# A shorter threshold search in step one, and eight sparse products beside the first search instead of four

## What was changed

In step 0 the search starts from 11 octaves (2^-11 of the row's sum up to the sum) instead of 15, with the same three coarse rounds and four fine rounds instead of five. The last bracket is 11/2^7 = 0.086 octaves wide; before it was 15/2^8 = 0.059. The flag for a lost row no longer has its shorter second search on the candidates: a flagged pair goes through all 20 rounds on whole rows. Eight spreads stand ahead of the first flips instead of four; the pairs 0 to 7 then bring 2, 1, 1, 1, 1, 1, 1, 0 further ones (before 2, 2, 2, 2, 2, 1, 1, 0), and use 3, 2, 2, 2, 2, 2, 2, 1 of those turned (before 4, 2, 2, 2, 2, 2, 1, 1).

```diff
+FIRST_RANGE = 11.0
+FIRST_RATIO = [2.0 ** (FIRST_RANGE / 2 ** (k + 1)) for k in range(STEPS)]
+FIRST_END = 2.0 ** -FIRST_RANGE
 COARSE = (3, 4)
-FINE = (8, 8)
+FINE = (7, 8)
...
-TURNED = 4
-SIDE_FIRST = (4, 4)
-SIDES = ((2, 2, 2, 2, 2, 1, 1, 0), (2, 1, 2, 1, 2, 2, 2, 0))
+TURNED = 8
+SIDE_FIRST = (8, 4)
+USES = (3, 2, 2, 2, 2, 2, 2, 1)
+SIDES = ((2, 1, 1, 1, 1, 1, 1, 0), (2, 1, 2, 1, 2, 2, 2, 0))
...
-            delayed = [("use_spread", t) for t in summed]
+            SUMMED.append(turned[:USES[a // 2]])
+            delayed, turned = [("use_spread", t) for t in SUMMED[-1]], turned[USES[a // 2]:] + [t for _, t in now]
...
                 body = staggered(now[:1] + mixes + now[1:])
-                tasks += body[:2] + delayed[:2] + body[2:4] + delayed[2:] + body[4:]
+                if len(now) > 1:
+                    tasks += body[:2] + delayed[:2] + body[2:4] + delayed[2:] + body[4:]
+                else:
+                    tasks += body[:5] + delayed[:1] + body[5:7] + delayed[1:] + body[7:]
...
-                            done.on(nc.vector.scalar_tensor_tensor(out=lost[:, two], in0=eighth[:, two],
-                                                                   scalar=RATIO[FINE[step]] * MARGIN, in1=th[:, two],
-                                                                   op0=ALU.mult, op1=ALU.is_ge))
                             link(nc.vector.tensor_scalar(out=hi[:, two], in0=th[:, two],
-                                                         scalar1=RATIO[FINE[step]] * MARGIN, scalar2=None,
+                                                         scalar1=FIRST_RATIO[FINE[step]] * MARGIN, scalar2=None,
                                                          op0=ALU.mult))
...
-                            if step:
-
-                                dve.wait_ge(vec_done, max(junk_free))
-                                whole_rows(i)
-                            else:
-                                bisect(i, FINE[step], lambda t: junk2[:, t % 2, :], lambda t: cand[:, t % 2, :])
-                                take(i, eighth)
-                                with dve.If(any_lost > 1):
-
-                                    dve.wait_ge(vec_done, max(junk_free))
-                                    whole_rows(i)
+                            dve.wait_ge(vec_done, max(junk_free))
+                            whole_rows(i)
```

More of the change, by code:

```diff
@@ L56 @@
 FIRST_EARLY = (2, 1)
-LIFTS_BEFORE = ({"mix": 1, "turn_mix": 1, "spread": 1, "use_mix": 1}, {"mix": 1, "odd_mix": 2, "second": 3})
+LIFTS_BEFORE = ({"mix": 1, "odd_mix": 1, "turn_mix": 1, "spread": 1, "use_mix": 1}, {"mix": 1, "odd_mix": 2, "second": 3})
 PLACES = ((0, 0, 6), (0, 0, 8))
@@ L90, in order_of_step @@
     first, side = side[:SIDE_FIRST[step]], side[SIDE_FIRST[step]:]
-    summed = [t for _, t in first]
+    turned = [t for _, t in first]
     first = staggered(first) if step == 0 else first
@@ L117, in order_of_step @@
                 body = staggered(now[:1] + mixes + now[1:])
-                tasks += body[:2] + delayed[:2] + body[2:4] + delayed[2:] + body[4:]
+                if len(now) > 1:
+                    tasks += body[:2] + delayed[:2] + body[2:4] + delayed[2:] + body[4:]
+                else:
+                    tasks += body[:5] + delayed[:1] + body[5:7] + delayed[1:] + body[7:]
             if a == NT - 4:
                 tasks += [("next_gk", q) for q in range(NQ - 1)]
-            SUMMED.append(summed)
-            summed = [t for _, t in now]
         else:
             tasks += now[:1] + mixes + now[1:]
-    assert not side
+    assert not side and (step or not turned)
     return tasks
@@ L143, in scalar_order @@
     for kind, t in order:
-        name = "odd_" + kind if step and kind == "mix" and t % 2 else kind
+        name = "odd_" + kind if kind == "mix" and t % 2 else kind
         if name in LIFTS_BEFORE[step] and (step, kind, t) not in HOSTED:
@@ L726, in _ @@
                             done.on(copy(aim[:, two], Zs[:, two], 2 * P_NUC))
-                            moved = done.on(copy(nth[:, two], Zs[:, two], -LOW_END * RATIO[0]))
+                            moved = done.on(copy(nth[:, two], Zs[:, two], -FIRST_END * FIRST_RATIO[0]))
                         if kind == "lift":
@@ L740, in _ @@
                             k = task[2]
-                            up = RATIO[k + 1]
-                            down = up / RATIO[k]
+                            up = FIRST_RATIO[k + 1]
+                            down = up / FIRST_RATIO[k]
                             if step == 0:
@@ L1226, in _, with bisect @@
                 tables = done.on(nc.vector.memset(downs[:, k:k + 1], up / RATIO[k]))
-            def bisect(i, first, unread, rows_of):
+            def bisect(i, unread, rows_of):
                 two = slice(2 * i, 2 * i + 2)
-                with dve.Fori(first, STEPS, 1) as k:
+                with dve.Fori(0, STEPS, 1) as k:
                     dve.sem_clear(slow_done)
@@ L1271, in whole_rows @@
                 dve.wait_ge(slow_done, 2)
-                bisect(i, 0, lambda t: junk[:, t % 2, :], lambda t: E[:, t % SLOTS, :])
+                bisect(i, lambda t: junk[:, t % 2, :], lambda t: E[:, t % SLOTS, :])
                 take(i, lost)
@@ L1302, in _ @@
                                                         op0=ALU.mult))
-                        start, factor = Zs, LOW_END * RATIO[0]
+                        start, factor = Zs, FIRST_END * FIRST_RATIO[0]
                         if step:
@@ L1332, in _ @@
                         k = unit[2]
-                        up = RATIO[k + 1] if k + 1 < STEPS else 1.0
-                        down = up / RATIO[k]
+                        up = FIRST_RATIO[k + 1]
+                        down = up / FIRST_RATIO[k]
                         dve.wait_ge(vec_done, compared[i])
@@ L1389, in _ @@
                                 upper = done.on(nc.vector.tensor_scalar(out=hi[:, two], in0=th[:, two],
-                                                                        scalar1=RATIO[coarse] * MARGIN, scalar2=None,
+                                                                        scalar1=FIRST_RATIO[coarse] * MARGIN, scalar2=None,
                                                                         op0=ALU.mult))
@@ L1480, in _ @@
                         dve.wait_ge(vec_done, max(junk2_free))
-                        if step:
[L1484 to L1489, removed]
-                        else:
[L1491 to L1494, removed]
+                        done.on(nc.vector.tensor_tensor(out=lost[:, two], in0=eighth[:, two], in1=cut[:, two],
+                                                        op=ALU.is_gt))
+                        link(nc.vector.scalar_tensor_tensor(out=low[:, two], in0=Ms[:, two], scalar=MARGIN,
+                                                            in1=Ts[:, two], op0=ALU.mult, op1=ALU.is_lt))
+                        link(nc.vector.tensor_tensor(out=lost[:, two], in0=lost[:, two], in1=low[:, two],
+                                                     op=ALU.max))
                         dve.wait_ge(vec_done, done.n)
@@ L1504, in _ @@
                         dve.wait_ge(vec_done, any_set)
-                        any_lost = dve.value_load(lost_any[:], min_val=0, max_val=2)
+                        any_lost = dve.value_load(lost_any[:], min_val=0, max_val=1)
                         with dve.If(any_lost > 0):
                             dve.wait_ge(vec_done, max(cut_set, *junk2_free))
-                            if step:
-                                dve.wait_ge(vec_done, max(junk_free))
-                                whole_rows(i)
-                            else:
-                                bisect(i, FINE[step], lambda t: junk2[:, t % 2, :], lambda t: cand[:, t % 2, :])
-                                take(i, eighth)
-                                with dve.If(any_lost > 1):
-                                    dve.wait_ge(vec_done, max(junk_free))
-                                    whole_rows(i)
+                            dve.wait_ge(vec_done, max(junk_free))
+                            whole_rows(i)
                     if kind == "rowsum":
```

## What the kernel has to compute

```python
h = jnp.maximum(_layernorm(x, axis=-1), 0.0)
x = x + _L0_gnn_ref(h, adj, ...)            # attention over adj, not touched
h = jnp.maximum(_layernorm(x, axis=-1), 0.0)
x = x + _L1_gnn_ref(h, adj, ...)

# _L1_gnn_ref, N = 2048, P_NUC = 0.9, STEPS = 2
S = S + jnp.eye(n, dtype=X.dtype)
Rf = S / jnp.clip(S.sum(axis=1, keepdims=True), 1e-12)
Rb = S / jnp.clip(S.sum(axis=0), 1e-12)[:, None]
Xf, Xb, Xa = (X, X, X)
Z = jnp.zeros_like(X)
for s in range(STEPS):
    # softmax of the logits of a row, cut to the fewest largest
    # entries that reach 0.9 of its sum
    A = _adj_from_feats(Xa, W1, W2, W3)
    Xf = Rf @ Xf
    Xb = Rb @ Xb
    Xa = A @ Xa
    Z = Z + (Xf @ U1[s] + Xb @ U2[s] + Xa @ U3[s])
Y = X + Z      # then layernorm with gamma and beta
```

## The kernel as it stood

| | |
|---|---|
| time, median of 3 | 1114.61 us (1114.42 to 1114.68) |
| profiled execution | 1114.9 us, its span 1113.1 us |
| PE busy | 971.5 us (87%) |
| DVE busy | 929.5 us (84%) |
| ACT busy | 652.6 us (59%) |
| mean granted clock of PE | 0.948 |

### Profiler output for the unedited kernel

The page is one execution under the profiler, slowest core; times in us unless marked ns, Lnnn a source line. Parts: engine busy times, 40 slices in busy tenths (PEclk is TensorE's granted clock), DMA queues, the critical chain, the costliest instruction groups (busy, mean ns, idle before and its releaser), DMA issues.

```text
span 1113.1 us, 13028 instructions
## 1 busy us (share of the span) xinstructions
PE 971.5 (87%) x3847; PEld 647.6 (58%) x3847; DVE 929.5 (84%) x3097; ACT 652.6 (59%) x1356; POOL 142.1 (13%) x157
## 2 busy tenths in 40 slices
PE   2899999953999999999979968999968996999993
PEld 1777785633666766667656633446545563556662
DVE  4799995598888898989899039989999999999988
ACT  3556886272677686868752337329494766749210
POOL 0000001010121111211111000311110100121215
PEclk9899999985999999999989978999989998999996
DMA  9303321220111202101100001211201110110122
GB/s 317 144 2 150 151 77 75 77 76 0 39 39 39 76 1 76 39 39 39 39 29 10 1 1 38 76 38 39 76 1 38 39 39 1 38 41 37 39 85 76
DMA packets 14858, 62.16 MB, mean 56 GB/s; under 512 B 1984, under 2 KB 8384, under 8 KB 8384
## 3 DMA queue, kind: packets, MB, share of 16 engines
q1 hardware_dynamic: 14784, 61.30, 15.0%
HBM read 57.10 MB, written 4.19 MB: 55 GB/s over the span
## 4 chain that ended last, share of the span: by engine, by line
PE 42%; DVE 36%; ACT 16%; issue 4%; SPq 1%; DMA 1%; DVEq 0%; ACTq 0%
PE banks L966 24%; PE banks L1079 7%; DVE mbuf L1316 5%; DVE arena L1402 5%; ACT lifted L735 3%; ACT lifted L732 3%; DVE nmax L1288 3%; PE banks L985 3%; PE banks L999 3%; DVE arena L1193 3%; DVE mbuf L1396 3%; ACT arena L559 3%; PE banks L956 3%; DVE arena L1531 2%; DVE arena L1197 2%
## 5 line engine op out<-in xcount | busy, mean ns | idle before, releaser
L966 PE MATMUL banks<-arena 128*128 128x256 f32 (+1 forms) x1024 | 349.3, 492 | 8.9 <-ACT arena L559 8.9
L966 PEld LDWEIGHTS banks<-arena 128*128 128x128 f32 x1024 | 190.6, 192 | 126.0 <-issue 112.1
L966 PE MATMUL banks<-Xn,arena 128*128 128x256 f32 (+1 forms) x1024 | 240.9, 383 | 0.7 <-ACT arena L559 0.7
L966 PEld LDWEIGHTS banks<-Xn,arena 128*128 128x128 f32 x1024 | 189.3, 191 | 38.8 <-issue 14.5
L559 ACT ACTIVATE arena<-banks 128x512 f32<-128x512 f32 (+3 forms) x206 | 104.8, 529 | 139.4 <-PE banks L985 88.9
L544 POOL TENSOR_TENSOR Xb<-Xb,arena 128x256 f32<-128x256 f32 x96 | 98.7, 1029 | 598.1 <-ACT arena L559 506.1
L1288 DVE TENSOR_REDUCE nmax<-banks 128x1 f32<-128x2048 f32 x32 | 73.0, 2281 | 87.0 <-PE banks L999 87.0
L1402 DVE MAX8 arena<-mbuf 128x8 f32<-128x64 f32 x1024 | 136.0, 210 | 2.2
L822 ACT ACTIVATE arena<-banks,nmax 128x2048 f32<-128x2048 f32 x32 | 62.9, 1966 | 121.0 <-DVE nmax L1288 121.0
L1316 DVE SCALAR_TENSOR_TENSOR mbuf<-arena,th 128x2048 uint8<-128x2048 f32 x56 | 132.8, 2408 | 0.9
L1016 PE MATMUL banks<-arena 128*128 128x257 f32 x512 | 116.7, 388 | 9.7 <-DVE arena L1197 9.7
(11 more groups left out here) (180 smaller groups left out, 1009.9 us busy)
## 6 DMA issues: line engine op xcount, KB each, us to landing
arena<-in_adj SPq DMA_DIRECT2D x48, 1024.0 KB, 4.8
Xb<-in_x SPq DMA_DIRECT2D x4, 512.0 KB, 8.2
x_scratch<-Xb SPq DMA_DIRECT2D x1, 2048.0 KB, 6.3
arena<-x_scratch SPq DMA_DIRECT2D x1, 2048.0 KB, 9.5
out<-Xb SPq DMA_DIRECT2D x2, 896.0 KB, 4.1
U12s<-in_L_gnn_U SPq DMA_DIRECT2D x4, 256.0 KB, 10.2
U3s<-in_L_gnn_U SPq DMA_DIRECT2D x2, 256.0 KB, 9.3
arena<-in_L_gnn_W SPq DMA_DIRECT2D x1, 256.0 KB, 2.7
```

The costliest lines, as they stand in the source:

```text
L966: last = nc.tensor.matmul(pr[:, n % 2, 0:width], panel[:, j * P:(j + 1) * P], right[:, j, 0:width], start=j == 0, stop=j == NT - 1)
```

## Measured

Run time went down by 1.0%.

The changed kernel takes 1102.68 us (median of 4 runs, 1101.49 to 1105.0) against 1114.64 us before: a ratio of 0.9897, interval 0.9881 to 0.9913. That is 12.0 us less. The profiled execution took 1101.49 us with a span of 1099.6 us, 13.5 us under the span before.

The account below looks back on a forecast made before the run. It took TensorE's hole in the first search, then VectorE's own length, as step 0's limits. First keep 1.5 us, first period 6, next five 11.5, last 1.5: together 20.5 us, so 1094 us, range 1086 to 1102.

Parts of the forecast that it names:

- The hole: TensorE's 30.05 us stand in step 0's first search: four moved spreads, about 30 us, fill it; first keep 1.5 us earlier.
- The first period: Step 0, from the first keep to the second: stated as 59 us today, to lose 6 us from two causes.
- The slow flips behind the hole: First period, flips after TensorE's long wait: their slowness goes, worth 2.5 us.
- The lost use of a spread: First period, TensorE's list: one use of a spread fewer, worth 3.5 us.
- the periods that lose a spread fall to VectorE's own length: Step 0, five periods after the first: each falls to about 46.3 us, giving 2.3 us each, 11.5 us.
- VectorE's length itself: One-spread period of about 49 us, less a fine round (1.5 us) and perhaps 1 us of logits wait: 46.3 us.
- The wait for the logits: VectorE after the keep, 3.5 us: perhaps 1 us goes; up to 8 us more in all if it shrinks wholly.
- The clock: TensorE's new waits ahead of each keep: if its clock sinks there, flips take longer and some gain is lost; no size.
- The end: From the last keep to step 1: no term in the sum, which ends with the last period's 1.5 us.
- The last period: Step 0, last distance between keeps: gives 1.5 us.
- The other side: Step 0 search loses a row; 20 whole-row rounds, about 105 us per pair, give about 1200 us; slower: chance 0.06.

## Looking back

### Why the prediction was wrong

**The hole: right.** It was forecast that four more of the sparse products (spreads), which need no search, would fill the 30.05 us in which TensorE stood during the first search. They did: the wait is gone, and the first keep (the step that zeroes what lies below the cut, and lets the transposes, the flips, begin) came 1.4 us earlier, forecast 1.5.

**The first period: right in size by luck.** It shrank by 6.3 us (forecast 6.0). It is 52.0 us long between keeps, not the 59 us that was stated, and only one of the two causes given took part. The slow flips behind the hole are gone, which brought 3.0 us (from the keep to the next maximum 15.19 us before, 12.21 after). The lost use of a spread (3.5 us) freed TensorE, but VectorE sets this period: its stretch from that maximum to the next keep fell from 36.8 to 33.4 us, by the fine round of 1.5 us and because fewer of its instructions lay beside an add of GpSimd (the kernel before has two passes of 0.98 and 0.93 us there, which elsewhere take 0.48 us each).

**The main cause of what was gained.** Step 0 had two limits of nearly the same length: TensorE's list of tasks, with the hole at its start, and VectorE's serial search. The change lowers both, and either half alone brings little: with the shorter search alone the kernel took 1112.2 us against 1113.7 us, with the new place of the spreads alone 1111.05 us, with both 12 us less than before. A middle period shows why. It is VectorE's stretch from the second maximum to the keep, and the way from there through flips and logits to the next such maximum. Before, these were 34.39 + 14.14 = 48.53 us. With the shorter search alone they were 32.91 + 15.33 = 48.24 us: VectorE is done earlier, but TensorE's list is full and the logits come no sooner (the wait for them grew from 3.50 to 4.98 us in the period after the sixth pair). With the new place alone they were 36.56 + 12.27 = 48.83 us: TensorE stands ready at the keep, but the additions of GpSimd have moved beside VectorE's fine rounds and take the gain back. When these additions were cut to 8 of 256 columns in that kernel, it took 1105.2 us instead of 1111.05. With both halves they are 34.22 + 13.25 = 47.47 us.

**The step that failed: "the periods that lose a spread fall to VectorE's own length", 46.3 us, for five periods, 11.5 us in all.** They gave 5.6 us. In its place the runs showed TensorE's list for the first period and a loop through ScalarE for the other four.

The first of the five is still bound by TensorE's list, which is late from the period with two spreads ahead of it: its flips begin 6.9 us after the keep, and it takes 53.17 us where it was 53.42. The other four are 46.7 to 47.6 us long, and in them TensorE waits for ScalarE. ScalarE works in a fixed order: the exponential, four lifts (its share of the coarse rounds), and behind the last lift the copy that frees TensorE's output buffer. TensorE stands 4.16 us for that copy, does the eight records of matmuls behind it (a matmul has two in the trace) partly at half clock (5.2 us instead of 3.4 to 3.5, at a granted clock of 0.68), then the flips, which begin 0.7 to 1.3 us after the keep would let them, and the logits, behind which the next exponential comes. This loop takes 47.25 us, read from the first matmul of one product that hosts flips to that of the next (364.75 to 412.00 us), and 47.9 us in the one of the four in which those records took 6.0 us. The profile's chain of releases goes through the copy in each of these periods. With eight rounds and without most of GpSimd's adds in step 0, when VectorE needed only 46.7 us, the shortest periods were again 47.25 us, with the same wait.

A sign of it was there before the change: in the one-spread period whose VectorE length the prediction took as its measure, TensorE stood twice for ScalarE, 3.8 us each time, the second time just ahead of the flips, which began 3.8 us after the keep:

```profile
566.11 3.78 PE L1079 MATMUL banks<-U3s,XT 128*128 128x512 f32 x4 [3.84 <-ACT XT L559]
```

**VectorE's length itself was forecast right by luck.** In the changed kernel it needs 34.2 us from the maximum to the keep and, with TensorE ready at full clock, 12.27 us from there to the next maximum: 46.4 us. But two effects cancel in that. The wait for the logits could give more than the 1 us that was assumed (from the keep to the maximum 14.15 us before, 469.91 to 484.06, and 12.27 us at best, of which 1.16 us are still waiting, so the wait could never have shrunk wholly). And in the stretch up to the keep, 32.9 us with the shorter search alone, 1.0 to 1.7 us more are lost since the adds of GpSimd, tied to TensorE's products, moved from beside the collect into the fine rounds, where instructions of 0.16 and 0.48 us then take 0.65 and 1.03 us. With eight rounds and the adds cut from 256 to 8 columns the stretch went from 36.56 back to 34.39 us. The Trainium skill's page "SBUF — State Buffer", section "Who interferes with whom", says that a VectorE instruction with two SBUF inputs contends with a GpSimd instruction that reads SBUF, and that one with at most one SBUF input does not, outside VectorE's two-port modes. The trace agrees for the one-spread periods of the changed kernel: the stretched instructions take two inputs, and the MAX8 of the collect, which takes one, stayed at 210 ns beside the same adds before. It does not hold for every instruction: with the last lift moved behind the copies and eight rounds, a TENSOR_SCALAR with one input took 0.62 to 0.68 us instead of 0.17 beside an add, and whether it ran in such a mode no run shows.

**The clock: named as a risk, not priced.** The prediction said that TensorE's clock might sink in new waits and make the flips slower. In the changed kernel it sinks, but the wait lies ahead of the products that use the spreads, and these pay, 1.8 us within the loop. With ScalarE's last lift moved behind the copies that TensorE waited for, a wait of 5.7 to 6.0 us lies right ahead of the flips; they start at half clock, the logits come 11.7 to 12.9 us later instead of 10.1, and the kernel took 1112.4 us. With 5.2 us of needless matmuls put into that wait it took 1101.7 us. The page "TensorE: Matmul & The Clock Gate" of the Trainium skill, section "What's actually happening", has it that the default state is throttled and activity releases it; by that rule, the filled wait should keep the speed, and it did (granted clock 1.00).

**The end: not in the sum.** The last period gave its 1.5 us, but the way from the last keep to step 1 became 1.8 us longer, as TensorE, with two uses of spreads instead of one in the last but one pair, reaches the last flips at 600.0 us when the keeps have been done since 597.7 us. So the forecast 20.5 us became 7.7 + 5.6 + 1.5 - 1.8 = 13.0 us in the profiled run, and 12.0 us in the median.

**The other side did not come.** No second search was run: VectorE's instructions fell from 3097 to 3041, by the seven of one fine round in each of eight pairs, and a lost pair would have added over a hundred.

**What stays open.** What the loop through ScalarE costs by itself is an estimate, 47.25 - 46.4 = 0.9 us a period: moving the last lift behind the copies took the wait away, and with the new wait filled by matmuls TensorE stayed at full clock, but VectorE's stretch then grew to 34.8 to 35.1 us and the periods stayed at 47.1 to 47.4 us. No run had the moved lift, the filled wait and no adds of GpSimd together, so that VectorE's 32.9 + 12.27 = 45.2 us as a period is an estimate too. The narrow adds were tried with eight rounds alone, not in the kernel before or in the changed one. Why the half clock lasts longer behind some waits than behind others of the same length (four records of matmuls took 2.6 to 3.8 us behind 4.16 us) was not tried.

### What to carry to other kernels

When work is moved from a full stretch into a hole, the stretch falls only to its next loop; follow that loop over every engine with a fixed order, with the waits and the clock behind the waits, before the moved work is counted as gain. Idle time of TensorE is best put in front of work that nothing waits for at once: a wait of 4.16 us ahead of spare products, with the half clock behind it, cost at most about 0.9 us a period (an estimate, 47.25 against the 46.4 us that VectorE needed), while matmuls that filled waits of 5.7 to 6.0 us ahead of the transposes that release the next tile took about 10 us off the kernel. And when a schedule shifts, look where GpSimd's passes now fall on VectorE's two-input instructions.

### What the runs showed that was not expected

- More TensorE work made a kernel faster: twelve needless matmuls in each of five products, put where TensorE would else have stood ahead of the flips, took it from 1112.4 to 1101.7 us.
- Small VectorE instructions took up to four times as long beside a GpSimd add: 0.16 to 0.65 us for two columns, 0.48 to 1.03 us for 256, in all 2.2 us of VectorE's 36.6 us from the maximum to the keep, with eight rounds and the spreads in their new place.
- Two halves of a change that alone bring 1.5 and 2.3 to 2.7 us brought 12 us together.
